# Routed experts of a two-layer transformer block: the low parts of the weights on VectorE instead of GpSimd

**Profile.** One profiled execution on the slowest core, in us unless ns is written; L12 is line 12 of the kernel. 1 busy time (PEld: TensorE's weight loads), 2 busy tenths in 40 slices (PEclk: granted clock), 3 DMA queues, 4 the chain that ended last, 5 costly groups with the idle time before them and its releaser, 6 DMA issues. The chain is left out here.

```text
span 2713.6 us, 52486 instructions
## 1 busy us (share of the span) xinstructions
PE 2370.4 (87%) x18157; PEld 2106.7 (78%) x18157; DVE 1686.4 (62%) x3875; ACT 1163.0 (43%) x2307; POOL 1388.2 (51%) x1255
## 2 busy tenths in 40 slices
PE   4399999997178885999999999548999999999999
PEld 2278888886168885888888888447999999999998
DVE  6477777776456764667676676364555555555555
ACT  1155555554156662555555555222333333333332
POOL 2444444443547674777877777323334333333433
PEclk9699999997589997999999999858999999999999
DMA  3355555542245452323323222200000000000001
GB/s 108 103 117 116 121 115 119 114 103 90 90 169 195 173 202 88 86 71 72 73 71 77 70 70 61 86 24 30 12 17 17 12 17 12 17 17 12 17 12 49
DMA packets 142806, 205.11 MB, mean 76 GB/s; under 512 B 43237, under 2 KB 123949, under 8 KB 137005
## 3 DMA queue, kind: packets, MB, share of 16 engines
q1 hardware_dynamic: 123116, 167.00, 22.4%
q0 software_dynamic: 19520, 35.91, 4.8%
HBM read 109.76 MB, written 26.87 MB: 50 GB/s over the span
## 5 line engine op out<-in xcount | busy, mean ns | idle before, releaser
L1970 POOL TENSOR_TENSOR e_hid_s<-e_hid,e_hid_s 128x512 fp32r<-128x512 f32 (+1 forms) x231 | 271.5, 1175 | 537.8 <-ACT e_hid_s L2030 537.8
L1999 DVE TENSOR_TENSOR e_hid<-e_sg,e_ps_u 128x512 f32<-128x512 f32 (+1 forms) x231 | 145.6, 630 | 386.0 <-ACT e_sg L2023 320.6
L865 POOL TENSOR_SCALAR a_prob<-a_prob,a_row_inv 100x361 f32<-100x361 f32 x256 | 307.1, 1201 | 138.4 <-DVE a_row_inv L913 130.8
L61 PE MATMUL e_ps_g<-all_x_s,e_w_s 128*128 128x512 f32 (+1 forms) x1386 | 325.9, 370 | 31.0 <-POOL e_w_s L1962 31.0
L1983 DVE SCALAR_TENSOR_TENSOR all_acc<-e_ps_d,e_wt,all_acc 128x256 f32<-128x256 f32 x825 | 343.1, 476 | 1.2 <-PE e_ps_d L61 1.2
L61 PEld LDWEIGHTS e_ps_d<-e_w_s,e_hid_s 128*128 128x128 f32 x2475 | 325.3, 190 | 11.9 <-POOL e_hid_s L1970 1.8
L61 PE MATMUL e_ps_d<-e_w_s,e_hid_s 128*128 128x256 f32 x2475 | 332.7, 283 | 1.3 <-POOL e_hid_s L1970 1.3
L61 PE MATMUL e_ps_u<-all_x_s,e_w_s 128*128 128x512 f32 (+1 forms) x1386 | 321.2, 367 | 0.0
L436 DVE TENSOR_REDUCE a_neg_max<-a_ps_e 100x1 f32<-100x361 f32 x512 | 248.1, 526 | 70.8 <-PE a_ps_e L619 70.0
L61 PEld LDWEIGHTS e_ps_g<-all_x_s,e_w_s 128*128 128x128 f32 x1386 | 241.5, 190 | 54.5 <-POOL e_w_s L1962 31.1
L61 PEld LDWEIGHTS e_ps_u<-all_x_s,e_w_s 128*128 128x128 f32 x1386 | 254.0, 188 | 31.7
(11 more groups left out here) (220 smaller groups left out, 4508.7 us busy)
## 6 DMA issues: line engine op xcount, KB each, us to landing
w_w<-in_w SPq DMA_DIRECT2D x40, 1024.0 KB, 6.7
a_ks<-a_kl SPq DMA_DIRECT2D x256, 90.5 KB, 2.1
a_ks<-a_kt_s SPq DMA_DIRECT2D x256, 90.2 KB, 3.0
e_w<-in_we SPq DMA_DIRECT2D x33, 384.0 KB, 3.1
a_ctx<-in_ctx POOLq DMA_DIRECT2D x32, 361.0 KB, 3.5
a_ks<-a_kt_s POOLq DMA_DIRECT2D x128, 90.2 KB, 3.0
a_ctx<-in_ctx SPq DMA_DIRECT2D x32, 361.0 KB, 3.4
a_qs<-q_parts SPq DMA_DIRECT2D x96, 100.0 KB, 4.2
```

The lines of the kernel that those rows point to most:

```text
L61: ins = nc.tensor.matmul(out, x, y, start=first and n == 0, stop=last and n == len(parts) - 1)
L865: nc.gpsimd.tensor_scalar(prob[n % 6][:, 0:NK], prob[n % 6][:, 0:NK], row_inv[:, b % 2, h:h + 1], None, ALU.mult).then_inc(n_ready, 1)
L1970: nc.gpsimd.tensor_tensor(hid_s[q][1][:, 0:cols], hid[q][:, 0:cols], hid_s[q][0][:, 0:cols].bitcast(F32), ALU.subtract).then_inc(hid_low, 1)
L1999: nc.vector.tensor_tensor(hid[q][:, 0:cols], sg[q][:, 0:cols], ps_u[q][:, 0:cols], ALU.mult).then_inc(hid_ready, 1)
```

**Timings so far.**

- time, median of 3: 2715.89 us (2714.36 to 2718.18)
- the profiled execution: time / span: 2715.38 / 2713.6 us
- matmuls of the first layer's experts: 761.8 to about 1053 us of the span
- busy from 925 to 1000 us (75 us): PE / DVE / ACT / POOL: 63.1 / 52.0 / 46.1 / 51.8 us
- granted TensorE clock there: 0.95
- VectorE, one each, 790 to 1020 us: L1630, L1637, L1646, L1659: 540, 692, 1218, 417 ns
- ScalarE, one each: L1253, L1684, L1688: 1044, 469, 1053 ns
- a weight load of 1 MB, from issue to landing: 6.7 us (median)

**Reference program.**

```python
feats = x.reshape(-1, 256)                       # 3200 tokens
eid = argmax(feats @ centroids.T, axis=1)
xhat = (feats - mu) * rsqrt(var + EPS)
for e in range(8):
    mask = (eid == e)[:, None]
    h = xhat * gamma[e] + beta[e]
    y = feats + relu(h @ w1[e] + b1[e]) @ w2[e] + b2[e]      # w1: 256x1024, w2: 1024x256
    alpha = sigmoid(feats @ centroids[e])[:, None]
    out = out + mask * (alpha * y + (1 - alpha) * feats)
```

**Patch.** The four subtractions of a tile that make the weights' low parts go from GpSimd's step to VectorE's: those of w2 and w1 now stand at the beginning of VectorE's step, ahead of the scaling of h. What remains on GpSimd is the store of y.

```diff
@@ gpsimd
             def tile(j, half, p):
-                if exists(j + 1):
-                    weights.low_parts(pool, nc.gpsimd.tensor_tensor, j * 4 + 6, w2[1 - p], w2_s[1 - p])
-                if exists(j + 2):
-                    weights.low_parts(pool, nc.gpsimd.tensor_tensor, j * 4 + 8, w1[p], w1_s[p])
                 pool.wait_ge(y_ready, (j + 1) * H2)
                 pool.dma_start(ys_dram[...], y[p][:, :, :]).then_inc(stored[p], 16)
@@ vector
             def tile(j, half, p):
+                if exists(j + 1):
+                    weights.low_parts(dve, nc.vector.tensor_tensor, j * 4 + 6, w2[1 - p], w2_s[1 - p])
                 if exists(j + 2):
+                    weights.low_parts(dve, nc.vector.tensor_tensor, j * 4 + 8, w1[p], w1_s[p])
                     scale_in(j + 2, p)
                 if exists(j + 1):
                     hid_low_parts(j + 1, 1 - p)
```

**Estimate beforehand.** It took each tile to be bound by a loop through GpSimd, period 14.77 us against TensorE's 12.15 us of work. 2716 minus 38 us of TensorE's waits for h gave 2678 us, between 2668 and 2689.

**After the run.** Change in run time: -1.8%.

The changed kernel takes 2667.57 us (2665.78 to 2669.21, four runs), against 2717.03 us for the kernel before in the same comparison. The ratio is 0.9819, with a 95% interval of 0.9802 to 0.9836: 49.5 us less. The profiled execution has a span of 2664.1 us, against 2713.6 us.

What follows compares the result with a forecast made beforehand.

Steps and rivals of the forecast that it cites:

- the loop: Per tile: GpSimd's subtractions hold VectorE's cast of h, delaying y, its store and GpSimd's next subtractions; period 14.77 us.
- The cast held by GpSimd: VectorE's small cast of h, typically 6.1 us beside GpSimd's subtractions, should fall to about 0.43 us.
- VectorE's room: VectorE's step, with 4.85 us of added subtractions, sums to about 10.5 us, below TensorE's 12.15; h about 3 us early.
- The way to a slower kernel: VectorE stalls at each tile's beginning for weight and high part; h, y late; period some 15.2 us, about 2724 us; slower 0.02.
- the gain's term in the sum: TensorE's waits for h, 39.9 us in 18 tiles, of which 38 us were taken as gained.
- clock dips would remain: In TensorE's tiles, remaining clock dips and the first tiles keep a little of the 39.9 us of waits.
- The rest of the sum: Stages after the experts' tiles only shift, so the 38 us gain carries through to the total.

**Why the prediction was right about the loop and wrong about the size.**

**The main cause, as measured.** Before the change the tile was bound by a closed loop: GpSimd's four subtractions (9.42 us) hold VectorE's small cast, behind the cast come the rest of h, the hidden low parts and y, and GpSimd, working in order, starts the next subtractions only when it has stored that y. The period was 14.77 us, while TensorE's work in a tile, without a pause, is 11.82 us. The second half of the loop in the kernel before, from h's low part to GpSimd's next subtractions:

```profile
884.87 0.69 DVE L1637 TENSOR_TENSOR e_h_s<-e_h_t,e_h_s 128x512 fp32r<-128x512 f32 x1
885.48 2.35 DVE L1646 TENSOR_TENSOR e_hid_s<-e_hid,e_hid_s 128x1024 fp32r<-128x1024 f32 x2
...
887.75 0.75 DVE L1659 TENSOR_TENSOR e_y<-e_ps_y,e_b 128x256 f32<-128x256 f32 x2
...
889.16 0.73 POOL L1614 DMA_DIRECT2D sorted_out<-e_y  x1 [4.62 <-DVE e_y L1659]
...
889.91 9.41 POOL L1259 TENSOR_TENSOR w_w_s<-w_w,w_w_s 128x1024 fp32r<-128x1024 f32 x4
```

The change opens the loop, and the 17 periods from the third up product's start to the last one's shorten from 250.94 us to 200.95 us, 50.0 us. Both links of the loop were shown. The link through the store: with only the store moved to SyncE, and all subtractions left on GpSimd, the period fell to 12.33 us and the kernel took 2668.5 us, as good in total as the change's 2667.6 us (in the experts alone it gained 41.7 us, the change 53.2 us). The link through VectorE: with GpSimd's subtractions put back into the changed kernel, on data that nobody reads, it took 2730.0 us, since they slowed VectorE, which was then full (179.25 us busy of 180). So the gain is not bought by the faster subtraction on VectorE (1.22 us against 2.4 us), and not in proportion to the work that leaves GpSimd: with half of it moved the time was 2666.1 us.

**The cast held by GpSimd** (6.1 us, predicted to fall to 0.43): right, all 20 casts take 0.43 us. That the hold is GpSimd's doing is shown by where the casts end. In the kernel before and in three other kernels (the store moved, half of the subtractions moved, GpSimd's work put back), 72 casts overlap a GpSimd subtraction, and every one of them ends 0.28 to 0.30 us behind the end of such a subtraction; the 8 that overlap none take 0.43 us. Written as a max of h with itself, the cast was held as well (5.7 us at the median). The Trainium skill, "SBUF — State Buffer", section "SBUF: two separate sides", says that GpSimd and VectorE share one pair of ports that only one of them holds at a time, that VectorE's instructions with two SBUF inputs contend for it too when GpSimd's instruction reads SBUF, and that the other engine blocks for the holder's whole instruction. The trace agrees that it blocks, and the max with its two SBUF inputs agrees as well. But the cast in the kernel before waited longer than one instruction: 6.17 us from 878.67, past the ends of two subtractions of 2.4 us, until the last ended at 884.53.

**VectorE's room** (a step of about 10.5 us within TensorE's step, h about 3 us early): right, if a little long. VectorE was busy 157.13 us of 190, which at 11.82 us a tile is 9.8 us, and h is complete 3.1 us ahead of its use.

**The way to a slower kernel** (VectorE stands still until a weight and its high part are there, so h and y come late): it didn't happen. VectorE waits 0.66 us for ScalarE at the beginning of a steady tile, and h is ready in time.

**The step that failed** is the gain's term in the sum. TensorE's waits for h summed to 39.9 us in 18 tiles, and the prediction took 38 us of them as the gain, "since the first tiles and remaining clock dips keep a little". 2678 us was forecast, at least 2668, and 2667.6 measured: the gain was 49.5 us, 11.5 us more than those 38. TensorE's idle time was the wrong measure of a period that something else sets. In the kernel before, the timeline of TensorE's up products shows it:

```profile
841.42 5.95 PE L61 MATMUL e_ps_u<-e_h_s,w_w_s 128*128 128x256 f32 x48 [2.70 <-DVE e_h_s L1637]
...
856.23 7.47 PE L61 MATMUL e_ps_u<-e_h_s,w_w_s 128*128 128x256 f32 x48 [2.73 <-DVE e_h_s L1637]
```

The up product at 856.23 takes 7.47 us, 1.5 us more than its neighbours, at a granted clock of 0.77 instead of 1.00. The wait of the one behind it, at 871.02, is 1.13 us in place of 2.7, and the period stays at 14.8 us. Slow TensorE work had filled part of the wait. Between the third up product and the last, the waits sum to 37.1 us; five such slow products hide 7.6 us in all; the rest of the 50.0 us is 5.3 us, or 0.3 us a tile. I put this rest down to the restarts: without a pause an up product takes 5.85 us instead of 5.96 and starts ahead of the modelled end of the down product. So the 12.15 us that the prediction read as TensorE's work in a tile was also too long; run through, it is 11.82 us. The other assumption, that clock dips would remain, failed too: the granted clock is 1.00 instead of 0.96 from 790 to 980 us, and no up product behind the first two takes over 5.9 us. The slow products came with TensorE's waits: with VectorE made too long and GpSimd without arithmetic, TensorE waited 0.9 to 3.0 us a tile and up products of 7.3 to 7.5 us came back; with waits of about 0.2 us in most tiles (the store moved alone) none did.

**The rest of the sum** ("the later stages only shift") was nearly right. The experts' last matmuls end 53.15 us earlier (1052.47 to 999.32: 50.0 from the periods, 1.5 from the third up product's start, 1.6 from the last tile), and the span 49.5 us. The 3.6 us are lost on the way to the second layer's experts, whose first matmul starts at 1841.5 us before and 1792.0 us after. In that stretch the clock dips did not go away: from 60 to 100 us behind the experts' end the granted clock is 0.96 after the change and 1.00 before it. Whether that takes the 3.6 us was not tried.

**What to carry to other kernels.**

Where a loop sets the period, work out the gain as the difference of periods: the loop against the uninterrupted work of what binds next. Here that was 50.0 us in 17 tiles, while the idle time of the waiting engine was 37.1 us, since slow products and restarts had filled a part of the slack. And before moving arithmetic off an engine that holds another, look at what its in-order queue waits for: here a store in front of the next tile's work closed the loop, and moving that one instruction brought as short a kernel (2668.5 us) as moving all the arithmetic (2667.6 us), though only 41.7 of the 53.2 us within the experts.

**What the runs showed of the hardware that was not expected.**

- A VectorE tensor_tensor with both inputs in SBUF is held beside a working GpSimd as the plain cast is: with the cast of h written as a max of h with itself it took 0.69 us alone and 5.7 us at the median. The scaling of h from PSUM kept its 0.54 us each (0.99 us for the two, at 877.64 in the kernel before) amid GpSimd's subtractions.
- The hold can outlast single instructions. Before the change the cast got in behind the last of GpSimd's four subtractions; with the store moved to SyncE it got in between the third and the fourth (879.36 us). Why it did there and not before stays open. With GpSimd's subtractions put back into the changed kernel, the two engines' subtractions alternated, one of each in about 2.84 us (VectorE's started at 883.00 and 885.83 us, GpSimd's at 882.06, 884.90 and 887.74).
- Pauses of about 1 to 4 us a tile went with a lower TensorE clock in four kernels (0.94 to 0.96 granted from 800 to 980 us, some up products 1.5 us longer); with the store moved to SyncE, where most pauses are about 0.2 us, and with none, the granted clock stayed at 1.00 (2.4 GHz).
